# Second attention: product in its own buffer with the heads outermost, biases of values and output added by GpSimd

**Profile.** One profiled execution on the slowest core, in us unless ns is written; L12 is line 12 of the kernel. 1 busy time (PEld: TensorE's weight loads), 2 busy tenths in 40 slices (PEclk: granted clock), 3 DMA queues, 4 the chain that ended last, 5 costly groups with the idle time before them and its releaser, 6 DMA issues. The chain is left out here.

```text
span 1771.7 us, 37876 instructions
## 1 busy us (share of the span) xinstructions
PE 1548.9 (87%) x13283; PEld 1234.1 (70%) x13374; DVE 1227.7 (69%) x2335; ACT 887.0 (50%) x1879; POOL 1001.4 (57%) x738
## 2 busy tenths in 40 slices
PE   3799999999968866899999999874699999999996
PEld 2577677777646654565656665464599999999996
DVE  3478877777767862888888888848755565655653
ACT  1566666666643324555555554320156555565553
POOL 3776766767404531555555555600277777777774
PEclk8899999999989987999999999955799999999998
DMA  6546555564410014343443434076177777777774
GB/s 210 165 132 192 166 162 183 140 194 136 140 53 2 0 41 107 87 108 95 102 103 93 112 92 107 23 277 233 66 202 220 208 212 219 208 221 219 203 224 111
DMA packets 113211, 255.59 MB, mean 144 GB/s; under 512 B 12480, under 2 KB 72128, under 8 KB 106880
## 3 DMA queue, kind: packets, MB, share of 16 engines
q1 hardware_dynamic: 72432, 151.31, 29.2%
q0 software_dynamic: 37440, 102.26, 21.1%
q10 hardware_dynamic: 3280, 1.25, 0.3%
HBM read 193.70 MB, written 61.08 MB: 144 GB/s over the span
## 5 line engine op out<-in xcount | busy, mean ns | idle before, releaser
L1102 POOL TENSOR_TENSOR c_pr<-c_pr,c_rden 128x1024 f32<-128x1024 f32 x128 | 247.5, 1934 | 246.4 <-DVE c_rden L1152 246.4
L1927 PE MATMUL e_ps_y<-e_w_high,e_hT 128*128 128x256 f32 x1248 | 231.6, 285 | 10.8 <-DMA e_w_low<-weights_low,low_at 10.7
L1911 PE MATMUL e_ps_h<-e_rowsT,e_w_high 128*128 128x256 f32 x1248 | 238.3, 284 | 1.6 <-DMA e_w_low<-weights_low,low_at 1.6
L336 ACT ACTIVATE a_pr<-a_ps_s,a_nmx 128x256 f32<-128x256 f32 x512 | 202.3, 492 | 56.2 <-DVE a_nmx L475 56.2
L1744 ACT ACTIVATE e_h<-e_ps_h,e_b_now 128x256 f32<-128x256 f32 x312 | 129.4, 465 | 167.8 <-PE e_ps_h L1911 151.5
L1133 DVE TENSOR_REDUCE c_mxb<-c_ps_s 128x64 bf16<-128x1024 f32 x128 | 152.8, 1194 | 85.8 <-PE c_ps_s L1254 82.6
L1911 PEld LDWEIGHTS e_ps_h<-e_rowsT,e_w_high 128*128 128x128 f32 x1248 | 200.9, 192 | 2.0 <-issue 2.0
L1927 PEld LDWEIGHTS e_ps_y<-e_w_high,e_hT 128*128 128x128 f32 x1248 | 191.3, 189 | 14.5 <-issue 14.1
L1802 POOL DMA_INDIRECT e_w_low<-weights_low,low_at x156 | 163.3, 1047 | 61.3 <-issue 35.4
L1848 DVE TENSOR_TENSOR e_hT<-e_h,e_hT 128x512 fp32r<-128x512 f32 x156 | 108.5, 696 | 111.4 <-ACT e_hT L1752 110.7
L1027 ACT ACTIVATE c_pr<-c_ps_s 128x1024 f32<-128x1024 f32 x128 | 131.3, 1026 | 99.8 <-PE c_ps_s L1263 98.3
(11 more groups left out here) (225 smaller groups left out, 3367.3 us busy)
## 6 DMA issues: line engine op xcount, KB each, us to landing
a_w_whole<-in_w SPq DMA_DIRECT2D x16, 1024.0 KB, 7.4
weights_low<-a_w_low SPq DMA_DIRECT2D x16, 1024.0 KB, 5.5
w<-in_w SPq DMA_DIRECT2D x8, 2048.0 KB, 22.5
k_parts<-a_k_parts SPq DMA_DIRECT2D x16, 384.0 KB, 2.6
q_parts<-a_q_parts SPq DMA_DIRECT2D x16, 384.0 KB, 3.7
a_k_stacked<-k_parts SPq DMA_DIRECT2D x16, 384.0 KB
a_q_stacked<-q_parts SPq DMA_DIRECT2D x16, 384.0 KB, 4.7
k_parts<-c_k_parts SPq DMA_DIRECT2D x16, 384.0 KB, 2.6
```

The lines of the kernel that those rows point to most:

```text
L336: last = act.activation(pr[:, par, QT * i + t, :], ps_s[:, par, i, t, :], ACT.Exp, bias=nmx[:, par, QT * i + t:QT * i + t + 1], scale=-1.0)
L1102: pool.tensor_tensor(pr[:, i, qs, :], pr[:, i, qs, :], rden[:, (2 * i + u) % DENS, :].unsqueeze(2).to_broadcast([P, HQ, H]), ALU.mult)\
L1911: last = pe.matmul(ps_h[:, f, :], w1_pair((w_high, w_low)[a], p)[:, c, P * (f % 2):P * (f % 2 + 1)], rowsT[b][:, c, :], start=c == 0 and ( ...
L1927: last = pe.matmul(ps_y[:, t, :], hT[a][:, p % 2, i, P * t:P * (t + 1)], w2_pair((w_high, w_low)[b], p)[:, i, :], start=p == 0 and t == 0 ...
```

**Old kernel.**

- median of 3 runs: 1777.46 us (1774.29 to 1777.77)
- the profiled execution: 1773.61 us, span 1771.7 us
- PE busy over the span: 1548.9 us (87%)
- DVE busy: 1227.7 us (69%)
- POOL busy: 1001.4 us (57%)
- ACT busy: 887.0 us (50%)
- GpSimd's product, 128 of them: 247.5 us busy, 246.4 us idle ahead of them

**Reference program.**

```python
# x, ctx: 16 x 256 x 256; 16 heads of 16
q = _split_heads(layernorm(x) @ Wq.T + bq)
k = _split_heads(ctx @ Wk.T + bk)
v = _split_heads(ctx @ Wv.T + bv)
scores = jnp.einsum('bhqd,bhkd->bhqk', q, k) / jnp.sqrt(jnp.float32(D_K))
probs = jax.nn.softmax(scores, axis=1)
attn = jnp.einsum('bhqk,bhkd->bhqd', probs, v)
x = x + combined @ Wo.T + bo          # combined: attn with its heads joined
```

**Modification.** The exponentials go to a buffer of their own, `ex`, of four half-blocks. VectorE sums them there. GpSimd reads `ex` in order and writes its product to `pr`, which now has the heads outermost: of each element written the next one lies 512 bytes on. `values` then reads the 128 columns of one head without gaps. ScalarE waits for the product four steps back, and GpSimd for the values that read `pr` last. The matmuls with `one_row` are gone. At the start of each batch GpSimd adds `bv` to the values in `va` (two instructions of 128x256) and `bo` to the rows of `x` (one instruction of 128x512), once these rows have been normalized.

```diff
-        pr = sb("pr", [P, U, P, H])
+        ex, pr = sb("ex", [P, 2, P, H]), sb("pr", [P, U, H, P])
...
     def numerators(b, i, u):
-                if u == 0 and (not isinstance(b, int) or b > 0):
-                    act.wait_ge(pv_done, b * U + i - U + 1)
+                if not isinstance(b, int) or n >= 4:
+                    act.wait_ge(pr_ready, n - 3)
                 act.wait_ge(shifted, n + 1)
-                act.activation(pr[:, i, HQ * u:HQ * (u + 1), :], ps_s[:, u, :, :].rearrange("p h q -> p q h"), ACT.Exp, scale=SCALE)\
+                act.activation(ex[:, i % 2, HQ * u:HQ * (u + 1), :], ps_s[:, u, :, :].rearrange("p h q -> p q h"), ACT.Exp, scale=SCALE)\
                     .then_inc(e_ready, 1)
...
+            def add_biases(b, par):
+                pool.wait_ge(v_ready, b + 1)
+                for t in range(QT):
+                    v = va[:, par, t, :, :].rearrange("p h (j c) -> p h j c", j=2)[:, :, :, 0:DK]
+                    pool.tensor_tensor(v, v, bv[:, :].rearrange("p (h j k) -> p h j k", j=2, k=DK), ALU.add).then_inc(v_biased, 1)
+                x = kit.x[:, bass.ds(QT * b, QT), :]
+                pool.wait_ge(xn_ready, b + 1)
+                pool.tensor_tensor(x, x, bo[:, :].unsqueeze(1).to_broadcast([P, QT, D]), ALU.add).then_inc(x_biased, 1)
...
     def probabilities(b, i, u):
+                if u == 0 and (not isinstance(b, int) or b > 0):
+                    pool.wait_ge(pv_done, b * U + i - U + 1)
                 pool.wait_ge(rden_ready, b * N + 2 * i + u + 1)
-                pool.tensor_tensor(pr[:, i, qs, :], pr[:, i, qs, :],
+                pool.tensor_tensor(pr[:, i, :, qs].rearrange("p h q -> p q h"), ex[:, i % 2, qs, :],
                                    rden[:, (2 * i + u) % DENS, :].unsqueeze(2).to_broadcast([P, HQ, H]), ALU.mult)\
                     .then_inc(pr_ready, 1)
...
             def body(b, par, first, last, ahead):
+                add_biases(b, par)
...
     def denominators(b, i, u, early, rows=None):
-                dve.tensor_reduce(den_n, pr[:, i, HQ * u:HQ * (u + 1), :], AX.X, ALU.add)\
+                dve.tensor_reduce(den_n, ex[:, i % 2, HQ * u:HQ * (u + 1), :], AX.X, ALU.add)\
...
     def add_rows(b, par, t):
+                dve.wait_ge(x_biased, b + 1)
                 dve.wait_ge(y_ps, j + 1)
...
     def step_v(b, par):
-                    pe.matmul(ps_b[:, t, :], one_row[:, :], bv[0:1, :], start=True, stop=False)
...
-                                         start=False, stop=c == KC - 1)
+                                         start=c == 0, stop=c == KC - 1)
...
     def step_y(j):
-                pe.matmul(ps_a[:, 0, :], one_row[:, :], bo[0:1, :], start=True, stop=False)
...
     def values(b, i, par):
                 if i == 0:
-                    pe.wait_ge(v_ready, b + 1)
+                    pe.wait_ge(v_biased, QT * b + QT)
...
-                                     pr[:, i, :, h], start=k == 0 and h < HP and h % 2 == 0, stop=k == QT - 1,
+                                     pr[:, i, h, :], start=k == 0 and h < HP and h % 2 == 0, stop=k == QT - 1,
```

More of the change, by code:

```diff
@@ L915, in attend_heads @@
         bv, bo = sb("bv", [P, D]), sb("bo", [P, D])
-        one_row = sb("one_row", [1, P])
         minus_i = sb("minus_i", [P, P], BF16)
@@ L945, in attend_heads @@
         oT_ready, y_ps, x_ready, mv_kept = sem("oT_ready"), sem("y_ps"), sem("x_ready"), sem("mv_kept")
+        v_biased, x_biased = sem("v_biased"), sem("x_biased")
         block = ctx.enter_context(nc.Block())
@@ L1006, in _ @@
             act.wait_ge(x_ready, 3)
-            act.wait_ge(zeros_ready, 2)
+            act.wait_ge(zeros_ready, 1)
             def step_xnT(b):
@@ L1089, in _ @@
             pool.memset(aggr[:, :, :, :], 0.0).then_inc(mv_kept, 2)
-            pool.memset(one_row[:, :], 1.0).then_inc(zeros_ready, 1)
             pool.memset(va[:, :, :, :, :], 0.0).then_inc(zeros_ready, 1)
+            def add_biases(b, par):
[6 more added lines that the diff above has]
+                pool.tensor_tensor(x, x, bo[:, :].unsqueeze(1).to_broadcast([P, QT, D]), ALU.add).then_inc(x_biased, 1)
             def keep_mean_var(b, par):
@@ L1100, in probabilities @@
                 qs = slice(HQ * u, HQ * (u + 1))
+                if u == 0 and (not isinstance(b, int) or b > 0):
+                    pool.wait_ge(pv_done, b * U + i - U + 1)
                 pool.wait_ge(rden_ready, b * N + 2 * i + u + 1)
-                pool.tensor_tensor(pr[:, i, qs, :], pr[:, i, qs, :],
+                pool.tensor_tensor(pr[:, i, :, qs].rearrange("p h q -> p q h"), ex[:, i % 2, qs, :],
                                    rden[:, (2 * i + u) % DENS, :].unsqueeze(2).to_broadcast([P, HQ, H]), ALU.mult)\
                     .then_inc(pr_ready, 1)
+            pool.wait_ge(misc_in, 16 * 4)
             def body(b, par, first, last, ahead):
+                add_biases(b, par)
                 for i in range(U):
@@ L1200, in _ @@
             pe.wait_ge(setup, 2)
-            pe.wait_ge(zeros_ready, 2)
+            pe.wait_ge(zeros_ready, 1)
             pe.wait_ge(misc_in, 16 * 4)
@@ L1238, in step_y @@
                 pe.wait_ge(oT_ready, j + 1)
-                pe.matmul(ps_a[:, 0, :], one_row[:, :], bo[0:1, :], start=True, stop=False)
                 for g in range(KC):
-                    last = pe.matmul(ps_a[:, 0, :], oT[:, g, :], wo[:, g, :], start=False, stop=g == KC - 1)
+                    last = pe.matmul(ps_a[:, 0, :], oT[:, g, :], wo[:, g, :], start=g == 0, stop=g == KC - 1)
                 last.then_inc(y_ps, 1)
```

**Estimate beforehand.** The prediction took TensorE's program order to bound the second attention's steady part. From 1777 us it took 32 for the bias products and 2 for contiguous reading, giving 1743 us, between 1715 and 1775.

**Effect.** Faster: a run takes 1.7% less time than it did.

| | before | after |
|---|---|---|
| median of 4 runs | 1775.96 us (1774.29 to 1777.77) | 1746.64 us (1740.64 to 1750.59) |
| ratio, with its 95% interval | | 0.9833 (0.9805 to 0.9861) |
| the profiled execution, span | 1773.61, 1771.7 us | 1750.59, 1748.8 us |
| first to last scores of the stage | 693.5 to 1139.1, 445.6 us | 690.5 to 1114.7, 424.2 us |
| from one load of context to the next, steady part | 28.7 us | 27.4 us |

The kernel became faster by 1.7%; its profiled execution is the slowest of its four. The last row is the length of a batch, read from the issues of the context loads (981.20, 1009.89, 1038.61 before; 963.77, 991.41, 1018.64, 1045.98 after).

The account below looks back on a forecast made before the run.

Parts of the forecast that it names:

- TensorE's order held the stage before: Second attention, steady part: TensorE's program order sets the pace, with PE busy 110.19 of 117 us (94%).
- The batch was put at 29.25 us: Second attention, steady part: 117 us was taken as four batches of 29.25 us each.
- Four bias products: TensorE, each batch: removing two for values and two for output frees 2.5 us, 40 over 16; 32 us counted on.
- VectorE keeps back the rest: VectorE's 24.8 us a batch stay, its turns tied to TensorE's, so only four fifths of 40 us return.
- the contiguous reading: Values on TensorE: reading a head's columns without gaps was given only 2 us over the stage.
- the pace of the weight loads: Values on TensorE: weight loads, about 50 ns each, may set the pace and not the 64-byte steps.
- The comparison with the first attention: Values: 62 ns a matmul of 128 columns against 67 with 256 contiguous, so half the columns is no faster.
- halved values: If contiguous reading halved the values, VectorE would limit near 26 us a batch, about 52 us under before in all.
- GpSimd's part costs nothing on the path: GpSimd at 17.6 us a batch, additions included, waits about as long as it works, so no cost.
- the way to 1840 us: GpSimd's gapped write doubles 1.93 to 3.9 us, needing 33 us a batch; slower by over 0.2% had chance 0.16.
- 2.1 were estimated: GpSimd's added bias work: 1024 elements more a batch, about 2.1 us.

**Why the prediction was right in its time and wrong in a step.**

The kernel became faster by 29 us, to 1746.64, where 1743 was predicted. The main cause is that the bias products left TensorE's program order, which held a batch at 28.7 us: with the biases on GpSimd and the exponentials in a buffer of their own, but the heads still innermost, a batch took 26.9 us and the kernel 1746.9 us, all of the gain. The new layout freed more of TensorE than the biases did and brought nothing on top, because from there on a ring of transfers held the batch.

- **That TensorE's order held the stage before: right.** It was busy 110.19 of 117 us and its scores waited for the transfers that stack keys and queries only once, at the stage's start. But the margin was narrow: the stacks landed 0.40 to 1.21 us ahead of the scores that read them. The batch was put at 29.25 us by dividing the window by four; the context loads show 28.7.
- **Four bias products, 2.5 us a batch, of which 32 us come back in all since VectorE keeps back the rest: right in size, not in its reason.** A product took 0.63 us. All of the change but the layout gave 28 us, 1.8 us a batch. The rest was kept back by the stacking transfers and not by VectorE: with the heads innermost the first scores of each batch start 0.23 us behind the landing of the stacks. Of the four products only the two of the value step (1.26 us) lie between these scores and the issue of the next stacks: that way took 7.26 us before and 5.82 then, and a further 0.43 us had been left. That the biases alone, without the separate buffer, give as much wasn't tried; in the kernel before the exponentials waited for the shifted scores (98.3 us) and in no place for the values that read the old buffer.
- **That the contiguous reading brings 2 us, because the values run at the pace of the weight loads: the step that failed.** The 32 matmuls went from 1.97 to 1.12 us when the columns of a head lay side by side, and back to 1.97 when only the layout was undone. That is 3.4 us a batch, or 54 us over the stage, on TensorE: 27 times the term. The comparison with the first attention, 67 ns for a matmul of 256 columns against 62 for one of 128, had two readings, and the gapped columns were the right one: without gaps a matmul of 128 columns takes 35 ns, half of the 67 for twice the columns. The 50 ns of a weight load stand in no row of the values: in the kernel before their 2048 loads kept the load path busy for 75.2 us, 37 ns each. The Trainium skill's page "SBUF — State Buffer" (section "Door 1: The DMA port swizzle") says that accesses which go to a new 16-byte line each time pay a penalty; the steps of 64 bytes do that, and the 1.97 against 1.12 us agrees.
- **That halved values would bring 52 us, down to VectorE's limit near 26 us a batch: not reached, since a limit in between was not seen.** This limit is the ring: the first scores of a batch, behind them in TensorE's order the value step (the projection of the context to the values), behind that the transfers that stack keys and queries, and, released by their landing 16.4 us after the last issue, the first scores of the next batch. TensorE now waits there 37.2 us in 14 batches (2.7 us each), and behind all but the first of these waits its clock is at the lower level for a stretch. Behind one it ran 3.5 us at a granted clock of 0.56, where the first scores took 1.03 us instead of 0.63 and the values 1.63 instead of 1.12. The Trainium skill's page "TensorE: Matmul & The Clock Gate" (section "What's actually happening") describes a gate that passes four or eight pulses of eight, by how busy the array has been; the 0.56 behind the wait, most of it at half, and 1.00 a few microseconds later agree. With only the value step moved ahead of the next batch's first scores, the wait and the slow stretch went, a batch fell from 27.4 to 25.3 us, and the kernel took 1726.7 us: 50 us under before (1776.95 beside it), close to the 52 that had been worked out, though from 29.25 and 26 us where 28.7 and 25.3 were measured.
- **So two errors cancelled, and that the total came out near 1743 us is luck in this part.** The layout was taken to free next to nothing on TensorE, and freed 54 us; the ring was not in the working, and took the gain. With the ring opened by that move, the heads outermost are worth 28.6 us (1726.7 against 1755.3 us), or 20.2 against the better order for the heads innermost (1746.9); with the ring, nothing (1746.6 against 1746.9). Buffer and layout alone, with the biases still on TensorE, gave 14 us (1761.6), and taking the biases away as well another 15.
- **GpSimd's part costs nothing on the path: nothing speaks against it.** The product that writes 512 bytes apart took 1.99 us instead of 1.93, so the way to 1840 us, a doubled product, fell. The additions took 2.7 us a batch where 2.1 were estimated. GpSimd is busy 76.30 of 117 us and stands idle 146.0 us for VectorE's inverses, and the values on TensorE wait for it 4.2 us in the whole stage.

What stays open: what the biases bring without the separate buffer, what the move of the value step alone would bring in the kernel before, and what holds the kernel with the heads innermost once the value step is moved (27.4 us a batch). There the stacks land 5.2 us or more ahead of the scores, and TensorE's order, busy 103.00 of 117 us, is only the likeliest.

**What to carry to other kernels.**

When the engine that holds a stage is relieved, the gain ends at the next limit, and that can be a ring of transfers for which no engine waits in the profile of before. Its signs stood there all the same: the queue waited for the copies of the values (67.6 us in 13 places), and the stacks landed within 1.21 us of the scores that read them. So follow each transfer back to what lets it be issued, add up issue, landing and the work up to the next issue, and take the time between a landing and its first reader as the most that a relief outside the ring can bring. A part of a change that gains nothing may be hidden behind such a ring, so try it again once the ring is open. Where an operand is read with gaps, compare the time for each column with an operation that reads without them before the weight loads are blamed.

**What the runs showed of the hardware.**

- A GpSimd product of 1024 elements a partition takes 1988 ns when it writes one element every 512 bytes, and 1934 when it writes in order.
- Matmuls in fp32 of 128 columns with weights of 32 columns: 32 records of them take 1.97 us with the columns 64 bytes apart, 1.12 us side by side.
- One queue's order matters far beyond the issue time: the context load of 256 KB lands 2.8 us after its issue ahead of the stacking transfers, and 17.6 us after it behind them. The last of those moves only 128 KB and takes 16.7 us. The transfers' view of the kernel after for 1045 to 1070 us shows the busy share in 40 slices in its first line:

```profile
DMA  0003842989999698841211111111121107999000
...
c_q_stacked<-q_parts SPq DMA_DIRECT2D x1, 384.0 KB, 6.4
...
c_q_stacked<-q_parts SPq DMA_DIRECT2D x1, 128.0 KB, 16.7
```

  After some nine microseconds, most of them busy, one or two tenths of the transfer engines' time is used for nearly nine more. Why so few are left with the rest wasn't tried.
- A wait of 1.37 us left the values behind it at 1.12 us, waits of 1.84 and 2.82 us were followed by values of 1.96 and 1.63 us. But a wait of 1.93 us was followed by 3.5 us at a granted clock of 1.00, so the length of the wait alone doesn't tell what the clock does behind it.
